# Weights and projection stages of an attention layer merged into one block, partition maxima by transposes, first attention operands loaded inside it

## Chip, cores and metric

The kernel runs on one core of a Trainium2 chip. The metric is the device time of one execution in microseconds, as the median of several runs.

## What is computed

X has shape (2, 2048, 512). The reference, cut to its core:

```python
xn = _layernorm(X)
s = attention(xn)              # its own layer norm with ln_g, ln_b; 16 heads of 32, causal softmax, then Wo, bo
h = square(relu(xn @ ternary(w_fc).T))              # 1280 hidden columns
g = silu(h @ ternary(w_proj).T)
out = X + s * g
# ternary(w): a = max(mean(|w|), 1e-5); a * (+1 where w > 0.7a, -1 where w < -0.7a, else 0)
```

## The kernel before

build() runs three blocks one after the other; each has one program for each engine, and an engine enters the next block only when all have left the last. The order on each engine is written by hand, and semaphores tie the engines together.

weights_block (L66) prepares the weights. For each of Wq, Wk, Wv, VectorE multiplies the rows by the layer norm's gain (L225) and takes the absolute maximum of each partition (L227); GpSimd takes the maximum over partitions (partition_all_reduce, L166); VectorE makes a power-of-two scale of it (scales, L205 to L213); ScalarE writes an f16 head of the scaled weights (L173) and VectorE an f16 tail (L219). Wo goes the same way without the gain. TensorE multiplies the layer norm's bias into the weights as passes of one column (L280, f32, each matmul in two passes), and later the output bias (L295). For w_fc and w_proj ScalarE sums absolute values (L180), VectorE compares with the threshold (L255, L256), TensorE transposes the ternary result in 20 banks (L307), ScalarE copies them out (L195). SP loads five short vectors as columns (L133) behind the first three weights, and X's first tiles (L142) only when Wq and Wk are used up.

project_block (L389) goes over 8 groups of 512 rows (4 chunks of each of the 2 batches; u is the batch). A group has 12 items (PJ_PER), four for each of Q, K, V. An item is 12 matmuls of 512 columns into one of four PSUM banks pjs (L683): head by head, head by tail and tail by head over four slices. ScalarE takes it out (L579, or L584 for V), GpSimd makes an f16 head (L553), VectorE the tail (L638), SP stores both to qk_dram (L506). Ahead of its items each group needs VectorE's statistics and first norm (L597 to L618), GpSimd's powers and second norm xn2 (L527, L529, L539), and eight transpose units, "f" of xn and "a" of xn2, each four f32 transposes into a ring of four banks tps (L658) with a head by ScalarE (L566) and a tail by VectorE (L625). These run one group ahead, behind items 3 to 10. In the last group, instead of units, the first 48 rounds of score maxima (PRE; 128 queries by up to 512 keys each) run behind the items: SP loads queries and keys from qk_dram into unused buffers (L500, L501), TensorE multiplies (L370), VectorE takes maxima (L378, L380).

attend_block (L807) starts with loads of queries, keys, maxima rows, values and tokens (L940 to L950), memsets of constants in the key buffer kb on GpSimd and VectorE (L1225, L1229, L1334), two transposes of the maxima (L1025), and then goes over attention items with rounds of maxima (L1019), scores (L1005), weighted sums (L1041) and feed-forward work (L1090, L1106) woven in.

## Time and profile before

| | us |
|---|---|
| median of 3 runs | 1717.8 (1716.2 to 1721.3) |
| the profiled execution | 1716.4 |
| its span | 1714.6 |
| PE busy | 1609.1 (94%) |
| VectorE busy | 1113.5 (65%) |
| GpSimd busy | 1079.9 (63%) |
| ScalarE busy | 929.2 (54%) |

A profile shows one execution. PE is TensorE, DVE VectorE, ACT ScalarE, POOL GpSimd, SPq the queue on which SP issues DMAs, PEld TensorE's weight loads. L12 is line 12 of the kernel. An idle time is given with what ended it. The clock is the granted clock of TensorE, 1.00 for 2.4 GHz and 0.50 for 1.2 GHz; ahead of its first record, at 48 us, it shows 1.00 whatever it was.

### The profile page before, as it was taken

The page shows a single profiled execution, that of the slowest core. Times are in us where ns is not written, and L with a number is a line of the kernel's source. Part 1 is how long each engine was busy: PE and PEld are TensorE (multiplying, and loading weights), DVE is VectorE, ACT ScalarE, POOL GpSimd, SP SyncE. Part 2 cuts the span into 40 slices and gives each one's busy share as a digit, 9 for nine tenths or more (in the row PEclk, how much of TensorE's full clock was granted, in tenths as well). Part 3 has the DMA queues.
Part 4 walks back from the last instruction along what each step waited for, and adds up shares of the span by engine and source line. Part 5 has one row for each costly group of instructions (what it writes and reads, how often), then busy time and mean ns, then how long its engine had stood idle before and what let it go on. Part 6 is the DMA issues. An engine that isn't in the chain of part 4 may idle for free.

```text
span 1714.6 us, 29864 instructions
## 1 busy us (share of the span) xinstructions
PE 1609.1 (94%) x10924; PEld 748.7 (44%) x10924; DVE 1113.5 (65%) x2429; ACT 929.2 (54%) x1917; POOL 1079.9 (63%) x585
## 2 busy tenths in 40 slices
PE   5599999776999999999999999999999999999986
PEld 5455555332444444444344444444444444343433
DVE  6644454255977877787787778677777777675122
ACT  3433333213666667576666757575666566564640
POOL 1132223103679488578948857895879587987956
PEclk9899999988999999999999999999999999999998
DMA  7144454517001210310121032105122322212225
GB/s 276 38 139 143 140 173 133 144 50 178 29 29 38 75 41 27 106 36 29 38 75 41 26 106 87 48 32 161 53 66 81 93 78 66 75 38 63 81 80 184
DMA packets 122436, 145.43 MB, mean 85 GB/s; under 512 B 11329, under 2 KB 88641, under 8 KB 122305
## 3 DMA queue, kind: packets, MB, share of 16 engines
q1 hardware_dynamic: 122304, 143.70, 27.6%
q8 instruction: 81, 1.33, 0.3%
q14 instruction: 51, 0.41, 0.1%
HBM read 85.73 MB, written 57.67 MB: 84 GB/s over the span
## 4 chain that ended last, share of the span: by engine, by line
PE 56%; POOL 16%; issue 2%; DVE 2%; DMA 1%; ACT 1%; SPq 0%; POOLq 0%; ACTq 0%
POOL acc L1242 13%; PE o_ps L1041 12%; PE mx_ps L370 11%; PE st_ps L1005 11%; PE ff_ps L1106 7%; PE ff_ps L1090 5%; PE mx_ps L1059 4%; PE mx_ps L1075 3%; PE st_ps L1008 2%; PE mx_ps L1055 1%; DVE mx L380 1%; POOL o L1253 1%; POOL y L1262 1%; POOL s_tl L1248 1%; DMA qc<-qk_split 1%
## 5 line engine op out<-in xcount | busy, mean ns | idle before, releaser
L1169 ACT ACTIVATE w<-st_ps 128x512 f32<-128x512 f32 (+1 forms) x1152 | 595.9, 571 | 400.8 <-PE st_ps L1005 220.8
L1242 POOL TENSOR_TENSOR acc<-acc,w 128x2048 f32<-128x2048 f32 x136 | 616.5, 4533 | 5.0
L380 DVE TENSOR_REDUCE mx<-mx_ps 128x1 f32<-128x512 f32 x752 | 502.7, 685 | 132.3 <-PE mx_ps L370 124.4
L370 PE MATMUL mx_ps<-kb,qc 96*128 96x512 f16 (+2 forms) x1232 | 422.0, 352 | 13.7 <-DMA qc<-qk_split 12.1
L1005 PE MATMUL st_ps<-qc,kb 98*128 98x512 f16 (+3 forms) x1280 | 354.4, 350 | 12.8 <-ACT w L1169 12.4
L1041 PE MATMUL o_ps<-w,vq 128*32 128x512 f32 (+3 forms) x2560 | 294.9, 542 | 0.0
L378 DVE CUSTOM_DVE_ANT_0 mx_ps<-mx_ps,mask_qk 128x128 f32<-128x128 f32 x480 | 235.8, 495 | 54.7 <-PE mx_ps L370 52.1
L1248 POOL TENSOR_TENSOR s_tl<-q,s_hd 128x256 f16<-128x256 f32 x160 | 107.4, 673 | 229.5 <-ACT s_hd L1198 229.4
L370 PEld LDWEIGHTS mx_ps<-kb,qc 96*128 96x128 f16 x1232 | 117.4, 97 | 223.5 <-DVE mx L380 68.7
L1005 PEld LDWEIGHTS st_ps<-qc,kb 98*128 98x128 f16 x1280 | 118.2, 98 | 166.7 <-ACT w L1169 97.1
L1090 PE MATMUL ff_ps<-xf,fc_T 128*128 128x256 f16 x1280 | 188.7, 272 | 0.0
L1090 PEld LDWEIGHTS ff_ps<-xf,fc_T 128*128 128x128 f16 x1280 | 122.9, 97 | 54.0 <-issue 0.6
L1242 POOL TENSOR_TENSOR acc<-w 128x2048 f32<-128x2048 f32 x24 | 108.8, 4533 | 54.7 <-PE mx_ps L1059 42.8
L553 POOL TENSOR_SCALAR qk_head<-qk 128x512 f16<-128x512 f32 x64 | 44.0, 695 | 134.9 <-DMA qk_split<-qk_tail 75.4
L579 ACT ACTIVATE qk<-pjs,qk_bias,unscale 128x512 f32<-128x512 f32 x64 | 49.8, 779 | 145.5 <-PE pjs L683 145.5
L1106 PE MATMUL ff_ps<-proj_T,s_hd 128*128 128x512 f16 x320 | 121.4, 379 | 5.1 <-POOL s_tl L1248 5.1
L1106 PE MATMUL ff_ps<-proj_T,s_tl 128*128 128x512 f16 x320 | 121.0, 378 | 0.0
L638 DVE TENSOR_TENSOR qk_tail<-qk,qk_head 128x512 f16<-128x512 f32 x64 | 49.1, 785 | 109.1 <-POOL qk_head L553 109.1
L1317 DVE RECIPROCAL den<-den 128x128 f32<-128x128 f32 x128 | 118.5, 937 | 0.0
L683 PE MATMUL pjs<-a_head,w_head 128*128 128x512 f16 x256 | 98.7, 386 | 1.9 <-DVE a_tail L625 1.9
L683 PE MATMUL pjs<-a_tail,w_head 128*128 128x512 f16 x256 | 98.8, 386 | 0.0
L1041 PEld LDWEIGHTS o_ps<-w,vq 128*32 128x32 f32 x2560 | 53.8, 108 | 102.3 <-issue 84.1
(148 smaller groups left out, 1961.9 us busy)
## 6 DMA issues: line engine op xcount, KB each, us to landing
xin<-in_L_attn_X SPq DMA_DIRECT2D x8, 1024.0 KB, 6.5
qk_split<-qk_head SPq DMA_DIRECT2D x64, 128.0 KB
qk_split<-qk_tail SPq DMA_DIRECT2D x64, 128.0 KB
v_split<-v SPq DMA_DIRECT2D x32, 256.0 KB, 5.7
qc<-qk_split SPq DMA_DIRECT2D x32, 256.0 KB, 3.8
kb<-qk_split SPq DMA_DIRECT2D x8, 1024.0 KB, 8.7
vq<-v_split SPq DMA_DIRECT2D x16, 512.0 KB, 7.2
xf<-xf_split SPq DMA_DIRECT2D x16, 512.0 KB, 3.4
```

What stands on the lines that cost most here:

```text
L370: return nc.tensor.matmul(bank[:, 0:w], q[0:96, h, i * P:(i + 1) * P], k[0:96, h, 0:w], start=True, stop=True)
L378: return nc.vector.tensor_tensor_reduce(bank[:, 0:w], bank[:, 0:w], kept["mask_qk"][:, G - w:G], 1.0, -BIG, ALU.add, ALU.max, mx[:, k % 2, ...
L380: return nc.vector.tensor_reduce(mx[:, k % 2, c, JT * h + i:JT * h + i + 1], bank[:, 0:w], AX.X, ALU.max)
L683: last = nc.tensor.matmul(pjs[:, i % RING], a, b, start=(k == 0 and n == 0), stop=(k == KT - 1 and n == 2))
L1005: last = nc.tensor.matmul(to, kb[0:98, u % 2, h, key * P:(key + 1) * P], qc[0:98, k % Q_RING, h, q0:G], start=True, stop=not diagonal)
L1041: last = nc.tensor.matmul(o_ps[d, q0:G], vq[:, key, d], w32[:, n % W_RING, h, at:at + G - q0], start=(key == 0), stop=(key == JT * g + JT ...
L1090: last = nc.tensor.matmul(ff_ps[:, 0:FT], kept["fc_T"][:, k, m * P:(m + 1) * P], xf[:, t, k], start=(k == 0 and t == 0), stop=(k == KT - 1 ...
L1106: last = nc.tensor.matmul(ff_ps[:], w[:, m, t * P:(t + 1) * P], kept["proj_T"][:, m], start=(m == 0 and w is s_hd), stop=(m == HT - 1 and ...
L1169: nc.scalar.activation(w32[:, n % W_RING, h, 0:cols], st_ps[:, (HQ * n + h) % 3, 0:cols], ACT.Exp, scale=SCALE).then_inc(s_exp, 1)
L1242: nc.gpsimd.tensor_tensor(acc[:], first[:], w32[:, n % W_RING], ALU.add).then_inc(s_add, 1)
L1248: nc.gpsimd.tensor_tensor(s_tl[:, m], q32[:, m % 2], s_hd[:, m], ALU.subtract).then_inc(s_sl, 1)
L1317: nc.vector.reciprocal(den[:, k % 2, c], den[:, k % 2, c]).then_inc(s_rec, 1)
```

## The change

weights_block and project_block become one front_block, and each piece of weights work gets a place in the queues by hand, written as conditions on the group g and the item i.

- SP loads the five vectors as 20 contiguous rows (transposed by TensorE), then X of group 0, Wq, Wk, Wv, X of group 1, Wo. w_fc is loaded in group 0 ahead of store 6, w_proj in group 2.
- The gain is applied by ScalarE. The maximum over partitions is a broadcast of the column, a transpose on TensorE ("g") and a reduction on VectorE.
- Everything that TensorE writes for others except the projection items, that is vectors "v", biases "b", maxima "g", units "x", sums "sum", ternary banks "w", output bias "o", rounds "r" and maxima rows "m", takes turns on the four banks tps in the fixed order FRONT. A turn waits until the one four before it has been read.
- Group 0's first item needs only the four "a" units and Wq; its four "f" units come behind items 4 to 7. An item still waits until the bank of four items before has been read; its matmuls go part by part (head by head, tail, weight tail) instead of slice by slice. Later groups' units come behind items 2 to 9, group 1's in pairs behind items 8 to 11.
- The head, tail, maximum and scale of K, V and O, the sums, comparisons and ternary banks lie in groups 0 to 4. kb and qc, attention's key and query buffers, are now allocated in build(), and until group 4 they hold raw weights.
- The 48 rounds are spread over groups 5, 6 and 7 (10, 16 and 22) and read kb and qc, which SP loads in group 4 (item 7) and group 7 (item 2). GpSimd writes the constants in eight memsets ahead of its heads of group 5. The maxima rows are stored at the block's end. attend_block begins without those loads, memsets and transposes.
- The loop over chunks is unrolled.

The diff's core; statistics, normalise, scales, tails, heads and comparisons keep their operations.

```diff
+def group_units(g):
+    if g == 0:
+        return [("x", 0, "a", j) for j in range(JT)] + [("x", 0, "f", j) for j in range(JT)]
+    return [("x", g, part, j) for j in range(JT) for part in ("f", "a")]
...
+def rounds_after(g, i):
+    quota = [0] * (PJ_PER * GROUPS)
+    for n in range(4, PJ_PER):
+        quota[PJ_PER * (GROUPS - 3) + n] = 2 if n in (7, 11) else 1
+    for n in range(PJ_PER):
+        quota[PJ_PER * (GROUPS - 2) + n] = 2 if n % 3 == 2 else 1
+    for n in range(8):
+        quota[PJ_PER * (GROUPS - 1) + n] = 3 if n < 6 else 2
+    done = sum(quota[:PJ_PER * g + i])
+    return range(done, done + quota[PJ_PER * g + i])
...
+def turns_after(g, i):
+    turns = []
+    if g == 0:
+        if i == 1:
+            turns.append(("g", K))
+        if i == 2:
+            turns += [("b", K, 0), ("b", K, 1)]
+        if i == 4:
+            turns.append(("g", V))
+        if i == 5:
+            turns += [("b", V, 0), ("b", V, 1)]
+        if 4 <= i < 8:
+            turns.append(group_units(0)[i])
+        if i >= 8:
+            turns += group_units(1)[2 * (i - 8):2 * (i - 7)]
+    elif g + 1 < GROUPS and 0 <= i - AFTER < 2 * JT:
+        turns.append(group_units(g + 1)[i - AFTER])
+    if (g, i) == (1, 2):
+        turns.append(("g", O))
+    if (g, i) in ((1, 8), (3, 3)):
+        turns.append(("sum", g // 2))
+    if g == 2 and 1 <= i <= 10:
+        turns.append(("w", i - 1))
+    if g == 3 and i >= 8:
+        turns.append(("w", i + 2))
+    if g == 4 and i < 6:
+        turns.append(("w", 14 + i))
+    if (g, i) == (3, 10):
+        turns.append(("o", 0))
+    if g == GROUPS - 1 and i in (9, 10):
+        turns.append(("m", i - 9))
+    return turns + [("r", r) for r in rounds_after(g, i)]
+FRONT = [("v", 0), ("b", Q, 0)] + group_units(0)[0:2] + [("g", Q)] + group_units(0)[2:JT] + [("b", Q, 1)] + [t for g in range(GROUPS) for i in range(PJ_PER) for t in turns_after(g, i)]
+AT = {what: e for e, what in enumerate(FRONT)}
+UNIT = {what: n for n, what in enumerate(t for t in FRONT if t[0] == "x")}
+OTHER = {what: n for n, what in enumerate(t for t in FRONT if t[0] not in ("x", "w"))}
...
+                for n, v in enumerate((ln_g, ln_b, bq, bk, bv)):
+                    sp.dma_start(vec_rows[KT * n:KT * (n + 1)], v.rearrange("(k p) -> k p", p=P)).then_inc(ld_vec, 16)
+                load_x(0)
+                load_w(Q, wq)
+                load_w(K, wk)
+                load_w(V, wv)
+                load_x(1)
+                load_w(O, wo)
+                sp.dma_start(bo_row[:], bo.rearrange("(a n) -> a n", a=1).to_broadcast([P, D])).then_inc(ld_bo, 16)
+                for g in range(GROUPS):
...
+                        if (g, i) == (GROUPS - 4, 7):
+                            sp.wait_ge(s_tern, 4)
+                            sp.wait_ge(s_tp, AT["w", 19] + 1)
+                            for r in range(RING):
+                                sp.wait_ge(st_qk[r], 32 * 3 * QK_PER // RING)
+                            load_quad_keys(sp, qk_dram, 0, slice(0, 2 * G), kb[:, 0, :, 0:2 * G], ld_first)
+                            for k in range(2):
+                                load_quad_queries(sp, qk_dram, 0, slice(k * G, (k + 1) * G), qc[:, k], ld_first)
+                        if (g, i) == (GROUPS - 1, 2):
+                            for r in range(RING):
+                                sp.wait_ge(st_qk[r], 32 * (GROUPS - 1) * QK_PER // RING)
+                            load_quad_queries(sp, qk_dram, 0, slice(2 * G, 3 * G), qc[:, 2], ld_rest)
+                            load_quad_keys(sp, qk_dram, 0, slice(2 * G, S), kb[:, 0, :, 2 * G:S], ld_rest)
...
+                for k in range(2):
+                    sp.wait_ge(s_tr, OTHER["m", k] + 1)
+                    for t in range(2):
+                        sp.dma_start(qc[96 + t:97 + t, k].rearrange("a h (i c) -> a (h i) c", i=JT), m_rows[:, k, t]).then_inc(ld_rows, 16)
...
+                        if g == GROUPS - 3:
+                            if i == 0:
+                                pool.wait_ge(s_tern, 4)
+                                pool.wait_ge(s_tp, AT["w", 19] + 1)
+                                pool.wait_ge(s_xn2, JT * (g + 2))
+                            else:
+                                pool.wait_ge(s_ph, QK_PER * g + i)
+                            nc.gpsimd.memset(kb[96:98, i // HQ, i % HQ], 256.0).then_inc(s_set, 1)
+                            pool.wait_ge(s_set, i + 1)
...
+                gain(Q, gained[:, 0])
+                gain(K, gained[:, 1])
+                for unit in group_units(0)[0:JT]:
+                    head(unit)
+                weight_head(Q, gained[:, 0], w_head[:, Q])
+                act.wait_ge(s_wt, KT)
+                gain(V, gained[:, 0])
...
+                        if (g, i) == (0, 1):
+                            weight_head(K, gained[:, 1], w_head[:, K])
+                        if (g, i) == (0, 5):
+                            weight_head(V, gained[:, 0], w_head[:, V])
+                        if (g, i) == (1, 3):
+                            weight_head(O, raw[:, O], kept["wo_head"][:])
+                        for what in turns_after(g, i):
+                            if what[0] == "x":
+                                head(what)
+                            if what[0] == "w":
+                                ternary_out(what[1])
+                        if (g, i) in ((1, 4), (2, 11)):
+                            absolute_sum(g // 2)
...
+                def whole_maximum(m, src):
+                    nc.vector.tensor_reduce(amax[:, m:m + 1], src, AX.XY, ALU.max, apply_absolute_value=True).then_inc(s_amax, 1)
+                    dve.wait_ge(s_amax, m + 1)
+                    nc.vector.tensor_copy(peak[:], amax[:, m:m + 1].to_broadcast([P, P])).then_inc(s_peak, 1)
+                def scales(m):
+                    e, c = AT["g", m], slice(m, m + 1)
+                    dve.wait_ge(s_tp, e + 1)
+                    nc.vector.tensor_reduce(gmax[:, c], tps[:, e % RING, 0:P], AX.X, ALU.max).then_inc(s_tr, 1)
...
+                dve.wait_ge(s_tp, AT["v", 0] + 1)
+                nc.vector.tensor_copy(vecs[:].rearrange("p v k -> p (v k)"), tps[:, AT["v", 0] % RING, 0:5 * KT]).then_inc(s_tr, 1)
+                statistics(0)
+                normalise(0)
+                dve.wait_ge(s_tr, 1)
+                bias(Q, 0)
+                dve.wait_ge(s_gain, KT)
+                whole_maximum(Q, gained[:, 0])
+                scales(Q)
+                for unit in group_units(0)[0:JT]:
+                    tail(unit)
+                bias(Q, 1)
+                weight_tail(Q, gained[:, 0], w_head[:, Q], w_tail[:, Q])
+                dve.wait_ge(s_gain, 2 * KT)
+                whole_maximum(K, gained[:, 1])
+                for g in range(GROUPS):
+                    if g > 0 and g + 1 < GROUPS:
+                        statistics(g + 1)
...
+                        if (g, i) == (0, 1):
+                            scales(K)
                         if i < QK_PER:
+                            qk_split(g, i)
+                        if (g, i) == (0, 1):
+                            weight_tail(K, gained[:, 1], w_head[:, K], w_tail[:, K])
+                        if (g, i) == (0, 2):
+                            dve.wait_ge(s_gain, 3 * KT)
+                            whole_maximum(V, gained[:, 0])
+                        if (g, i) == (0, 4):
+                            scales(V)
+                        if (g, i) == (0, 3):
+                            statistics(1)
+                        if (g, i) == (0, 6):
+                            weight_tail(V, gained[:, 0], w_head[:, V], w_tail[:, V])
+                        if (g, i) == (1, 1):
+                            dve.wait_ge(ld_w[O], 16)
+                            whole_maximum(O, raw[:, O])
+                        if (g, i) == (1, 2):
+                            scales(O)
+                        if (g, i) == (1, 5):
+                            weight_tail(O, raw[:, O], kept["wo_head"], kept["wo_tail"])
...
+                        if (g, i) == (GROUPS - 1, 8):
+                            dve.wait_ge(s_tr, OTHER["r", PRE - 1] + 1)
+                            for k in range(2):
+                                nc.vector.tensor_reduce(mm[:, k], mx[:, k, 0:k + 1].rearrange("p c e -> p e c"), AX.X, ALU.max).then_inc(s_mm, 1)
...
+                        if (g, i) == (0, 7):
+                            normalise(1)
+                        if (g, i) == (1, 0):
+                            dve.wait_ge(s_tr, OTHER["b", V, 1] + 1)
+                            nc.vector.tensor_copy(vb_wide[:], vb[:].rearrange("p (k a) -> p k a", a=1).to_broadcast([P, KT, P])).then_inc(s_vbw, 1)
+                        if (g, i) in ((1, 9), (3, 4)):
+                            above(g // 2)
+                        if (g, i) in ((1, 11), (3, 6)):
+                            below(g // 2)
+                        if (g, i) == (3, 8):
+                            output_constants()
...
+                def turn(what):
+                    e = AT[what]
+                    if e >= RING:
+                        old = FRONT[e - RING]
+                        if old[0] == "x":
+                            pe.wait_ge(s_tt, UNIT[old] + 1)
+                        elif old[0] == "w":
+                            pe.wait_ge(s_tc, old[1] + 1)
+                        else:
+                            pe.wait_ge(s_tr, OTHER[old] + 1)
+                    return tps[:, e % RING]
...
+                def item(g, i):
+                    I, u = PJ_PER * g + i, g % 2
+                    if I >= RING:
+                        pe.wait_ge(s_pa, I + 1 - RING)
+                    m, mt = divmod(i, KT)
+                    a_units = max(UNIT[t] for t in group_units(g) if t[2] == "a") + 1
+                    if i == 0:
+                        pe.wait_ge(s_th, a_units)
+                    ws = slice(mt * P, (mt + 1) * P)
+                    for part in range(3):
+                        if i == 0 and part == 1:
+                            pe.wait_ge(s_tt, a_units)
+                        for k in range(KT):
+                            if g == 0 and mt == 0 and part == 0:
+                                pe.wait_ge(s_wh, m * KT + k + 1)
+                            if g == 0 and mt == 0 and part == 2:
+                                pe.wait_ge(s_wt, m * KT + k + 1)
+                            a, w = a_tail if part == 1 else a_head, w_tail if part == 2 else w_head
+                            pair = (w[:, m, k, ws], a[:, u, k]) if m < V else (a[:, u, k, ws], w[:, m, k])
+                            last = nc.tensor.matmul(pjs[:, i % RING], *pair, start=(part == 0 and k == 0), stop=(part == 2 and k == KT - 1))
+                    last.then_inc(s_pj, 1)
...
+                pe.wait_ge(s_ones, 6)
+                pe.wait_ge(ld_vec, 80)
+                nc.tensor.transpose(turn(("v", 0))[:, 0:5 * KT], vec_rows[:], kept["ident32"][0:5 * KT, 0:5 * KT]).then_inc(s_tp, 1)
+                pe.wait_ge(s_tr, 1)
+                bias(Q, 0)
+                for unit in group_units(0)[0:2]:
+                    transpose_unit(unit)
+                whole_maximum(Q)
+                for unit in group_units(0)[2:JT]:
+                    transpose_unit(unit)
+                bias(Q, 1)
+                for g in range(GROUPS):
                     for i in range(PJ_PER):
+                        item(g, i)
...
-                load_queries(0)
-                load_keys(0)
-                load_queries(2)
-                load_queries(1)
-                store_rows(0)
-                store_rows(1)
+                load_queries(3)
                 load_values(0, 0)
-                load_queries(3)
                 load_tokens(0)
                 load_values(0, 1)
                 load_queries(4)
...
```

## Rows read from the trace of the kernel before

**Rows 1.** The page, part 1: engine, busy us (share of the span) xinstructions.

```profile
PE 1609.1 (94%) x10924; PEld 748.7 (44%) x10924; DVE 1113.5 (65%) x2429; ACT 929.2 (54%) x1917; POOL 1079.9 (63%) x585
```

**Rows 2.** Windows by stage: from:to and length, busy us of each engine (xinstructions), clock, DMA.

```profile
13.30:60.30 47.00, 37.50 (x268) 33.83 (x268) 40.18 (x60) 27.14 (x28) 3.77 (x4) 0.96 0.49 184
60.30:79.00 18.70, 6.08 (x33) 5.31 (x34) 10.73 (x25) 4.45 (x8) 5.09 (x6) 0.63 0.00 0
79.00:322.00 243.00, 243.00 (x1237) 125.34 (x1238) 115.99 (x224) 87.59 (x140) 72.26 (x98) 1.00 0.47 146
322.00:391.00 69.00, 46.36 (x189) 18.84 (x186) 29.48 (x88) 8.61 (x12) 4.96 (x8) 0.88 0.31 89
```

**Rows 3.** Timeline, end of the front: start us, us, engine, what, [idle before <- releaser].

```profile
388.04 0.60 ACT L584 ACTIVATE v<-pjs 128x512 f32<-128x512 f32 x1 [3.08 <-PE pjs L683]
...
391.15 3.51 POOL L1225 MEMSET kb<- 2x4096 f16 x1 [20.30 <-POOLq L462]
...
403.87 0.61 PE L370 MATMUL mx_ps<-kb,qc 96*128 96x512 f16 x1 [12.07 <-DMA qc<-qk_split]
```

**Rows 4.** Timeline, the weights stage and the first norms.

```profile
13.30 13.81 PE L280 MATMUL w_bias<-vectors,xin 128*128 128x1 f32 x64 [13.30 <-DMA vectors<-in_L_attn_bv]
...
17.41 0.69 POOL L166 PARTITION_ALL_REDUCE gmax<-amax  x1 [13.21 <-DVE amax L227]
...
18.89 2.29 DVE L227 TENSOR_REDUCE amax<-w_gained 128x1 f32<-128x2048 f32 x1
...
38.35 5.14 PE L295 MATMUL w_obias<-wo_raw,v_bias_wide 128*128 128x512 f32 x8 [1.34 <-DVE v_bias_wide L244]
...
39.63 4.45 ACT L180 ACTIVATE pr_gt<-w_proj_raw 128x5120 f16<-128x5120 f32 x1
...
61.19 2.47 DVE L597 BATCH_NORM_STATS2 st<-xin 128x6 f32<-128x512 f32 x4 [4.99 <-SPq L483]
...
68.75 0.55 DVE L610 TENSOR_SCALAR xn<-xin,mv,r 128x512 f32<-128x512 f32 x1 [4.35 <-POOL r L527]
...
71.42 2.71 POOL L539 TENSOR_SCALAR xn<-xn,r 128x512 f32<-128x512 f32 x4 [0.26 <-POOL r L529]
...
78.99 0.39 PE L683 MATMUL pjs<-a_head,w_head 128*128 128x512 f16 x1 [1.86 <-DVE a_tail L625]
```

**Rows 5.** DMA issues up to 130 us: KB each, median us to landing.

```profile
xin<-in_L_attn_Wq SPq DMA_DIRECT2D x1, 1024.0 KB, 5.4
...
wv_raw<-in_L_attn_Wv SPq DMA_DIRECT2D x1, 1024.0 KB, 10.1
```

**Rows 6.** Timeline of a steady group.

```profile
112.47 2.46 DVE L597 BATCH_NORM_STATS2 st<-xin 128x6 f32<-128x512 f32 x4
...
121.54 0.78 ACT L579 ACTIVATE qk<-pjs,qk_bias,unscale 128x512 f32<-128x512 f32 x1 [1.81 <-PE pjs L683]
...
122.15 2.23 POOL L553 TENSOR_SCALAR qk_head<-qk 128x512 f16<-128x512 f32 x3
...
124.13 0.78 ACT L579 ACTIVATE qk<-pjs,qk_bias,unscale 128x512 f32<-128x512 f32 x1 [1.81 <-PE pjs L683]
...
126.02 0.69 DVE L638 TENSOR_TENSOR qk_tail<-qk,qk_head 128x512 f16<-128x512 f32 x1 [0.51 <-POOL qk_head L553]
...
127.16 0.78 ACT L579 ACTIVATE qk<-pjs,qk_bias,unscale 128x512 f32<-128x512 f32 x1 [1.76 <-PE pjs L683]
```

**Rows 7.** Windows of 5 us in the last group, PE alone, then clock and DMA.

```profile
355.00:360.00 5.00, 4.23 (x13) 0.66 0.17 52
```

**Rows 8.** Waits of PE from 322.5 to 404 us: total, times, longest.

```profile
PE tps L370 <- DVE mx L378: 8.9, 4, 2.3
PE tps L370 <- DMA f_tail<-qk_split: 8.6, 1, 8.6
```

**Rows 9.** DMA issues from 300 to 405 us: KB each, median us to landing.

```profile
v_split<-v SPq DMA_DIRECT2D x8, 256.0 KB, 2.2
```

**Rows 10.** The page, part 5: the heads on GpSimd.

```profile
L553 POOL TENSOR_SCALAR qk_head<-qk 128x512 f16<-128x512 f32 x64 | 44.0, 695 | 134.9 <-DMA qk_split<-qk_tail 75.4
```

816 lines of the change are left out of this document (351 added, 465 removed).

## The prediction

> **What bounds the kernel now.** I read four views, in this order. First the page: TensorE is busy for 94% of the span [rows 1], so what can be won lies in the few stretches where it isn't. Second the table by stage [rows 2]. From 79.0 to 322 us PE is busy all the time, but the weights stage gives it 37.50 us of work in 47.00, the stretch from 60.30 to 79.00 only 6.08 in 18.70, and the last projection group 46.36 in 69.00. Third the order of time at the end of the front part [rows 3] and at its start [rows 4]: who waits for whom. Fourth a steady group [rows 6] and the last group's waits [rows 8]. A reader should see in them that project_block's middle is bound by PE alone, and that what lies before and behind it is bound by chains through in-order queues.
>
> Attention begins with its first round of maxima at 403.87 us [rows 3]. Behind that point the change leaves the same instructions in the same order, so I take the 1311 us behind it as they are, and forecast only the time of that first round. The profiled execution took 1716.4 us (span 1714.6), 1.5 under the median of the runs, 1717.8; the difference that I work out is taken off that median.
>
> **The start: first item at 79.0 us before, 26.0 after.** Now the column vectors hold everything back until 13.30 us [rows 4], and X is loaded only once the query and key weights are used up. The change loads 20 contiguous rows ahead of X. With five issues of some 0.5 us, then X and Wq, and landings as now (5.4 us for the first MB, 10.1 for the third, so about 2.4 for each further one [rows 5]), X is there at about 8.7 and Wq at 11. From the first statistics at 61.19 to the end of the last xn2 at 74.13 (71.42 + 2.71) the chain took 12.9 us, 4.35 of it VectorE's wait for GpSimd's first power [rows 4]. I keep that: xn2 is done at 21.6. Beside it VectorE, free at 18.8, takes the maximum of Wq (2.29 [rows 4]) to 21.2, PE transposes it, six small operations of about 0.2 give the scale at 22.9, and the heads of Wq start at 23.4. The second half of the query bias is 16 passes at 13.81 / 64 = 0.216 us [rows 4], 3.5 us on PE behind the last transpose at 22.5. So item 0 starts at 26.0.
>
> The maximum over partitions costs little either way: GpSimd takes 0.69 us for one [rows 4], and a transpose and a reduction I bound by 0.2 and 1.0. I take 0.5; the price is in the order, since it now sits in PE's and VectorE's queues.
>
> **PE's work between item 0 and the last item: 301.5 us.** ScalarE's starts at 121.54, 124.13 and 127.16 [rows 6] show an item of 12 matmuls as 2.59 us, and one with a transpose unit as 3.03, so 0.44 for the unit and 2.59 / 12 = 0.216 for a matmul of 512 columns. 96 items are 248.6; 60 units (four now stand ahead of item 0) 25.8. The 20 ternary banks have eight matmuls of 128 columns, a quarter of 0.216 each: 8.6. The 48 rounds have the columns of 36 full ones: 7.7. Biases of K and V are 64 passes, seen only at 0.216 (13.8 us), and at half of it if the clock is up between projection items: I take 6.9. The output bias took 5.14 [rows 4]; eight passes at twice 0.216 are 3.4, and the 1.7 between is what a start at the lower clock costs. I take 3.4, and 0.5 for small transposes.
>
> **Stalls that the new order brings: 32 us (bounds 12 and 55).** The weights work, 40 us on VectorE and 27 on ScalarE, moves into groups 0 to 3, where these engines have room (115.99 and 87.59 of 243 us [rows 2]). What counts is the order in their queues.
> - Group 0, 9.4 us. Item 0 runs at the lower clock and waits for the tail of Wq, 1.9. Behind the two bias blocks, passes of one column, the next item may be cold: I take one of two, 1.7. VectorE normalises group 1 only after split 7, and GpSimd makes xn2 only after its eighth head: its first tile is ready 5.3 us behind item 7 (1.4 for ScalarE and the head, 0.7 split, 0.5 xn, 0.6, 1.1 power, 0.75 xn2 and handshakes), PE is there 2.2 sooner; it also waited 1.0 for xn, and is cold then, 1.7. The last head before group 1 takes 0.9.
> - Group 1, 9.0 us. PE's turn for the maximum of Wo stands behind item 2, 8.2 us into the group. Its input comes from VectorE behind statistics and norms of group 2, split 0, the wide bias, split 1 and the maximum. Statistics at 112.47 to GpSimd's first head at 122.15 is 9.7 us [rows 6]; with 0.7 ahead, 0.6 for the head, 0.7 + 0.4 + 0.7 (a split is 0.69 [rows 6]) and 2.4 for the maximum that is 15.2. PE waits 7.1 us, items 3 to 11 queued behind it, and ScalarE and VectorE get nothing new. A cold restart makes it 9, rounded.
> - Groups 2 to 4, 1.5 us. ScalarE's sums (4.45 us [rows 4]) and VectorE's comparisons lie beside items that have four banks in hand. Without that cover each would cost up to 4.5.
> - Group 5, 5.0 us. GpSimd's memsets, 3.51 for half a buffer [rows 3], become eight of about 1.75 ahead of its heads: 2.4 us a head where an item has 3.2. The heads begin 9.7 us into the group, so the first rounds, each four banks behind a tail, wait 1.6, 2.5 and 0.9.
> - Group 6, 6.7 us. The second round after item 2 needs the bank of the round after item 0, which VectorE reads behind statistics and norms: 13.0 us against 8.7, so 4.3, then cold, 1.7, and 0.7 later.
> - Group 7, 0.5 us. With three rounds an item, four banks suffice: the one needed was filled an item back or two.
>
> In sum 301.5 + 32 = 333.5 us from item 0 to the end of item 95, where now it is 309.0 (79.0 [rows 4] to 388.0 [rows 3]). The groups become 24.5 us longer, since they take in the weights work, and lose some 30 of waits and cold items in the last one, 8.6 of them the wait for operands [rows 8], where the mean clock is 0.88 [rows 2] and goes down to 0.66 [rows 7].
>
> **The end.** Now from 388.0 to 403.87: 15.9 us, 12.07 of them for queries and keys [rows 3]. After: the value tile, 0.6, its store, 0.5, four stores of maxima rows, 2.5, a landing of 2 to 2.5 (a value store landed in 2.2 [rows 9]) and the change of block, 0.4: 6.5 us. Values and tokens are then issued within 3 us and land 9 us later; their first users came 10 and 12 us behind the first round. That cover is thin; without it 2 us more.
>
> SP's queue: the loads for attention (six issues of 0.65) stand ahead of one pair of stores in group 4, and weights loads of 2.5 MB ahead of others in groups 0 and 2. GpSimd already waits 75.4 us for stores [rows 10] and PE doesn't notice; I take nothing, with 4 as the other bound.
>
> First round: 26.0 + 333.5 + 6.5 = 366.0 against 403.9, so 37.9 less. Forecast 1717.8 - 37.9 = 1679.9, say 1680.
>
> **Rivals.**
> 1. Fewer stalls: the handshakes overlap better than a walk from queue to queue shows, and no restart is cold; 12 of the 32 us. For it: from 79.0 to 322 us PE never waits, with similar chains. Against it: the wait in group 1 is plain arithmetic. 1660.
> 2. More stalls: chains that I took as hidden come through (the sums, stores that hold up heads, both items behind the biases). 22 us more: 1702.
> 3. The early start isn't reached, because the vectors still come as late as now, 13.3 us and not 6: item 0 at 33. 1687.
> 4. Slower. Four banks now serve tiles, ternary blocks, rounds and maxima in one fixed order. Now PE waits up to 2.3 us for a bank in the last group [rows 8]. If each of the 28 items with rounds in groups 5 to 7 waits so, and half of them restart cold, 3 us each, that is 84 us where I count 12: 72 more, 1752. It decides from (37.9 + 12) / 28 = 1.8 us an item. For it: the clock of 0.66 [rows 7]. Against it: now there are four to five rounds an item, and after at most three.
>
> The Trainium skill, "TensorE: Matmul & The Clock Gate", section "A second HAM failure mode: psum-queue depth-cycling", says that a kernel which cycles through PSUM banks can idle so often between its bursts that the clock swings and throughput falls. The trace agrees for the last group [rows 7]. By that rule rival 4 would hold; by the count of rounds to banks it doesn't.
>
> **How the numbers follow.** Forecast 0.50, rival 1 0.20, rival 2 0.17, rival 3 0.06, rival 4 0.04; 0.03 that gains and losses cancel. The forecast's own stretch is 1669 to 1691; with rivals 1 to 3 at their values 1658 to 1702. About 0.3% (5 us) is what a measurement of this kernel can tell from no change. All cases but the last two are faster by more: faster 0.93, same 0.03, slower 0.04.
>
> **What would show it.** Right: the first projection matmul near 26 us; a wait of PE for the maximum of Wo near 7 us in group 1, and one for a round in group 6 near 4; the last item ending near 360, attention's first round near 366, and from there 1311 us to the end. Wrong: PE runs through group 1 without a wait (rival 1), many waits of 2 us with a clock below 0.8 from 240 us on (rival 4), or more than 1315 us behind the first round.

## The result and the profile after

| | before | after |
|---|---|---|
| median of the runs | 1719.55 us (1716.17 to 1722.26) | 1676.35 us (1675.66 to 1680.24) |
| profiled execution, its span | 1716.4, 1714.6 | 1675.66, 1673.9 |
| first attention round | 403.87 | 361.99 |

The ratio is 0.975 (95% interval 0.9729 to 0.9771): 43 us less. The profiled executions differ by 40.7 us, of which 41.9 are gained ahead of attention's first round; 1.2 are given back behind it. Timed again on another occasion, the changed kernel took 1677.67 us beside 1718.79, and attention's first round began at 363.00: one execution differs from another by about 1 us there.

The page's first line of after, TensorE and the others; it answers to [rows 1].

```profile
PE 1605.2 (96%) x10929; PEld 741.9 (44%) x10929; DVE 1106.6 (66%) x2441; ACT 937.5 (56%) x1941; POOL 1082.3 (65%) x587
```

PE has 4 us less to do and 37 us less to idle in. The order of time at the start of after (start, us, engine, line, operation, count, and in brackets the idle time before it and what ended it) answers to [rows 4]:

```profile
0.74 0.39 SPq L275 DMA_DIRECT2D vec_rows<-in_L_attn_ln_g  x1
...
2.50 0.41 SPq L262 DMA_DIRECT2D xin<-in_L_attn_X  x1
...
10.64 5.26 ACT L399 ACTIVATE qc<-kb,vectors 128x512 f32<-128x512 f32 x8 [4.80 <-DMA kb<-in_L_attn_Wq]
...
12.17 0.55 DVE L492 TENSOR_SCALAR xn<-xin,mv,r 128x512 f32<-128x512 f32 x1 [1.15 <-POOL r L355]
14.69 2.70 POOL L365 TENSOR_SCALAR xn<-xn,r 128x512 f32<-128x512 f32 x4
...
20.90 3.41 PE L693 MATMUL tps<-vectors,kb 128*128 128x1 f32 x16
...
21.64 0.71 ACT L404 ACTIVATE w_head<-qc,scale 128x512 f16<-128x512 f32 x1
...
24.18 1.87 PE L747 MATMUL pjs<-a_head,w_head 128*128 128x512 f16 x4
```

The five vectors are issued in 1.7 us, xn2 is done at 17.4, and item 0 starts at 24.18. VectorE waits 1.15 us for the first power (of the variance, made by GpSimd; every norm needs one), where before it waited 4.35 [rows 4].

The stretches from the first matmul of item 0 to the last one of item 95, one line for each group (length, busy time and count of PE, PEld, DVE, ACT, POOL, then clock, DMA share, GB/s):

```profile
24.18:79.38 55.20, 50.80 (x260) 28.72 (x260) 33.42 (x68) 22.14 (x37) 10.13 (x14) 0.91 0.36 118
79.38:124.18 44.80, 37.56 (x180) 18.71 (x181) 27.98 (x52) 18.47 (x25) 10.36 (x14) 0.92 0.39 116
124.18:163.98 39.80, 39.23 (x257) 22.20 (x256) 22.06 (x43) 17.49 (x30) 11.74 (x15) 1.00 0.57 202
163.98:203.97 39.99, 39.99 (x220) 21.25 (x218) 21.81 (x38) 18.45 (x26) 12.71 (x13) 1.00 0.40 133
203.97:241.22 37.25, 37.25 (x227) 20.52 (x225) 17.38 (x39) 15.66 (x27) 10.63 (x15) 1.00 0.56 168
241.22:278.36 37.14, 36.18 (x188) 18.52 (x187) 16.64 (x39) 12.50 (x20) 23.85 (x22) 1.00 0.47 158
278.36:321.06 42.70, 39.06 (x195) 19.61 (x193) 23.94 (x60) 12.59 (x21) 10.34 (x14) 0.96 0.31 99
321.06:356.81 35.75, 35.70 (x170) 16.07 (x168) 19.45 (x50) 8.52 (x12) 4.94 (x8) 1.00 0.50 149
sum 332.63, PE 315.77 PEld 165.60 DVE 182.68 ACT 125.81 POOL 94.69; mean PE 39.47 PEld 20.70 DVE 22.83 ACT 15.73 POOL 11.84
```

PE idles 332.6 - 315.8 = 16.9 us here. Groups 2 to 4 have the ternary banks and the output bias beside their items and hardly wait. The last group is 35.75 long, with next to no idle time; before, from its first item to the last value tile at 388.04 [rows 3], this line answers to it:

```profile
321.01:388.04 67.03, 47.35 (x193) 19.32 (x191) 29.48 (x88) 8.62 (x13) 4.96 (x8) 0.87 0.32 91
```

What is left of waiting stands almost all in groups 0, 1 and 6, and the table of PE's waits from 0 to 365 us names it (us in total, times, longest):

```profile
PE tps L700 <- DVE peak L504: 7.2, 1, 7.2
PE tps L693 <- DMA kb<-in_L_attn_Wq: 6.5, 1, 6.5
PE mx_ps L106 <- PEq L255: 5.2, 1, 5.2
...
PE tps L106 <- DVE mx L114: 3.6, 1, 3.6
PE tps L685 <- POOL xn L365: 3.2, 2, 2.0
PE tps L685 <- DVE xn L492: 1.5, 1, 1.5
```

The first is PE's turn for the maximum of Wo, in group 1; the fourth shown is the second round behind item 2 of group 6. How both look in PE's order of time, with group 0's bias block of K ahead of them and the end of the front block behind:

```profile
33.92 3.63 PE L693 MATMUL tps<-vectors,kb 128*128 128x1 f32 x32
37.41 1.10 PE L747 MATMUL pjs<-a_head,w_head 128*128 128x512 f16 x4
38.31 1.91 PE L747 MATMUL pjs<-a_tail,w_head 128*128 128x512 f16 x4
...
94.98 0.48 PE L700 MATMUL tps<-ident,peak 128*128 128x128 f32 x1 [7.24 <-DVE peak L504]
95.25 1.91 PE L747 MATMUL pjs<-a_head,w_head 128*128 128x512 f16 x4
...
290.81 0.39 PE L106 MATMUL tps<-kb,qc 96*128 96x256 f16 x1 [3.64 <-DVE mx L114]
290.99 1.91 PE L747 MATMUL pjs<-a_head,w_head 128*128 128x512 f16 x4
...
361.99 1.12 PE L106 MATMUL mx_ps<-kb,qc 96*128 96x512 f16 x3 [5.18 <-PEq L255]
```

Four matmuls of 512 columns take 1.03 us at 2.4 GHz and 1.91 at 1.2 (the records overlap a little): behind both waits PE is at the lower clock. Behind the bias block shown (32 passes of one column, 3.63 us) the first four matmuls still run at the higher clock and the next eight at the lower; behind the block of V slow matmuls follow too. Attention's first round answers to the 12.07 us for operands in [rows 3]: it now waits 5.18 us, for PE's own entry into the block.

### The profile page after: what moved, and what is told of

Read it like the earlier page. It is cut to its first block, busy times and chain, and to the rows that moved or that the text cites. A ratio compares the mean times of both kernels' runs of the same rounds, so it can differ in the third digit from the quotient of the medians.

```text
span 1673.9 us, 29031 instructions
## 1 busy us (share of the span) xinstructions
PE 1605.2 (96%) x10929; PEld 741.9 (44%) x10929; DVE 1106.6 (66%) x2441; ACT 937.5 (56%) x1941; POOL 1082.3 (65%) x587
## 4 chain that ended last, share of the span: by engine, by line
PE 58%; POOL 16%; issue 2%; DVE 2%; DMA 1%; ACT 0%; SPq 0%; POOLq 0%; ACTq 0%
POOL acc L1330 13%; PE o_ps L1136 12%; PE mx_ps L106 11%; PE st_ps L1100 11%; PE ff_ps L1201 7%; PE ff_ps L1185 6%; PE mx_ps L1154 5%; PE mx_ps L1170 3%; PE st_ps L1103 2%; PE mx_ps L1150 1%; DVE mx L116 1%; POOL o L1341 1%; POOL s_tl L1336 1%; DMA gt<-gate 1%; POOL y L1350 1%
## 5 line engine op out<-in xcount | busy, mean ns | idle before, releaser
L1103 PE MATMUL st_ps<-mask_kq,identb 128*128 128x128 bf16 x512 | 96.8, 221 | 0.0
L1411 DVE SCALAR_TENSOR_TENSOR y<-mx_ps,out_scale,out_bias 128x512 f32<-128x512 f32 x32 | 23.9, 748 | 109.4 <-PE mx_ps L1170 98.7
```

Source lines behind the costliest of these rows:

```text
L1103: last = nc.tensor.matmul(to[:, 0:P], kept["identb"][:], kept["mask_kq"][:], start=False, stop=True)
```

## The experiments

All twelve runs, with the time, the ratio to the kernel before that ran beside it, and the start of attention's first round in the profiled execution:

| kernel | us | ratio (95%) | first round |
|---|---|---|---|
| the changed kernel again | 1677.67 | 0.9757 (0.9742 to 0.9771) | 363.00 |
| maximum of Wo later | 1668.37 | 0.9705 (0.9686 to 0.9725) | 354.79 |
| rounds of group 6 later | 1674.26 | 0.9741 (0.9724 to 0.9759) | 358.47 |
| bias blocks in halves | 1674.55 | 0.9741 (0.9725 to 0.9758) | 359.71 |
| these three together | 1661.20 | 0.9656 (0.9641 to 0.9671) | 345.78 |
| maxima on GpSimd | 1705.50 | 0.9922 (0.9904 to 0.9939) | 388.62 |
| before, with one GpSimd operation more | 1714.79 | 0.9983 (0.9972 to 0.9993) | 401.30 |
| rounds in the last group | 1685.81 | 0.9810 (0.9791 to 0.9828) | 370.13 |
| operands loaded again | 1689.15 | 0.9833 (0.9817 to 0.9850) | 375.01 |
| vectors as columns, first | 1677.77 | 0.9770 (0.9752 to 0.9789) | 362.97 |
| vectors as rows, behind | 1683.66 | 0.9800 (0.9783 to 0.9817) | 368.30 |
| vectors as columns, behind | 1684.47 | 0.9803 (0.9787 to 0.9820) | 368.96 |

The intervals of "rounds of group 6 later", "bias blocks in halves" and "vectors as columns, first" overlap those of the changed kernel. By their times alone these three can't be told from it; what is said of them rests on the traces.

**The wait for the maximum of Wo.** Its turn, scale and head move four items down, its tail three.

```diff
-    if (g, i) == (1, 2):
+    if (g, i) == (1, 6):
         turns.append(("g", O))
```

> The changed kernel with one piece moved: TensorE's turn for the maximum of Wo stands behind item 6 of group 1 and not behind item 2; its scale follows there, its head behind item 7, its tail behind split 8. VectorE's maximum itself stays where it was. Theory A (TensorE waits 7.2 us there because the turn stands ahead of its input in two in-order queues, and restarts at the lower clock): the wait goes, and 1.7 us of slow matmuls with it, so the last item ends 8.9 us sooner and the time falls from 1676 to about 1667.5. Rival (VectorE's queue is what is short in group 1, and the wait only shows it): the same 7 us come back as waits behind items 6 to 11 or at the start of group 2, and the time stays within 2 us of 1676.

Measured: 8.0 us less than the changed kernel. The wait of 7.2 is gone and no other in group 1 takes its place. In group 2 one for the tail of an "f" unit came up:

```profile
PE tps L685 <- DVE f_tail L551: 2.0, 1, 2.0
```

The stall was nothing but the place of the turn in PE's queue. The first round came 7.2 us earlier, not 8.9: the slow restart went with the wait, but this wait of 2.0 came up, and group 0, which the edit doesn't touch, took 1.3 us longer in this execution, where PE was at the lower clock for longer.

**The round in group 6.** Items 0 to 2 get no rounds, 3 and 4 one, 5 to 11 two each.

```diff
-    for n in range(PJ_PER):
-        quota[PJ_PER * (GROUPS - 2) + n] = 2 if n % 3 == 2 else 1
+    for n in range(3, PJ_PER):
+        quota[PJ_PER * (GROUPS - 2) + n] = 1 if n < 5 else 2
```

> The changed kernel with the 16 rounds of group 6 placed behind items 3 to 11 (one behind items 3 and 4, two behind the others) instead of behind all twelve. Theory A (the second round behind item 2 waits 3.6 us for the bank that VectorE empties only behind the statistics and norms of group 7): that wait and its slow restart go, about 5 us less, 1671; two rounds and a unit behind one item leave waits of at most 0.5 us. Rival (four banks are too few for rounds and units together): with two rounds behind each of items 5 to 9 next to a unit, waits of about 1 us appear at each of them and the time stays or rises, 1676 to 1680.

Measured: the first round 3.5 us earlier, the median 2.1 us lower. The wait of 3.64 for VectorE's maximum is gone with its slow restart, and one of 1.22 for a tail came up at 298.05 us:

```profile
298.05 0.28 PE L106 MATMUL tps<-kb,qc 96*128 96x256 f16 x1 [1.22 <-DVE f_tail L551]
298.17 1.03 PE L747 MATMUL pjs<-a_head,w_head 128*128 128x512 f16 x4
```

Behind that shorter wait the matmuls go at the higher clock.

**The bias blocks.** The two halves of each block stand behind two items (1 and 2, 4 and 5) instead of one.

```diff
         if i == 1:
-            turns.append(("g", K))
+            turns += [("g", K), ("b", K, 0)]
         if i == 2:
-            turns += [("b", K, 0), ("b", K, 1)]
+            turns.append(("b", K, 1))
```

> The changed kernel with the two halves of the bias of K behind items 1 and 2 and those of V behind items 4 and 5, where both halves stood behind item 2 and item 5. TensorE's work is the same, but its one-column passes come in blocks of 1.7 us between items and not of 3.5. Theory (3.5 us of one-column passes let the clock fall, and the items behind both blocks started at 1.2 GHz: matmuls of 0.427 us for 3.4 us): no slow matmuls behind them, 1.7 us less for each, so 3.4 us less if nothing else is late, 1673. Rival (the clock falls with the share of such passes and not with their length): the slow matmuls stay, 1676.

Measured: no item behind a half is slow (second and third row; the same for all four):

```profile
30.76 1.84 PE L693 MATMUL tps<-vectors,kb 128*128 128x1 f32 x16
32.47 1.02 PE L747 MATMUL pjs<-a_head,w_head 128*128 128x512 f16 x4
33.33 1.03 PE L747 MATMUL pjs<-a_tail,w_head 128*128 128x512 f16 x4
```

Group 0 ends 2.6 us sooner, the first round begins 2.3 sooner, where I expected 3.4. The items behind the blocks gained 1.7 us each. Elsewhere the time that PE spent at the lower clock differed from the first execution, by up to 1.5 us at a place and in both directions: group 6 became 1.2 us longer, behind a wait of the same length (3.7).

The other runs show how far this holds. Ten executions have the blocks whole, 20 blocks: behind 17 slow matmuls follow, at once or a few matmuls later, and behind three none do. One of the three is in the changed kernel itself, timed again:

```profile
34.79 3.63 PE L693 MATMUL tps<-vectors,kb 128*128 128x1 f32 x32
38.28 1.02 PE L747 MATMUL pjs<-a_head,w_head 128*128 128x512 f16 x4
```

The others are the first blocks of the two versions with vectors behind three loads. Only in these three executions had PE been at the lower clock until into item 1. Two executions have halves (this one and the three moves together), and behind none of the eight halves are there slow matmuls. So the halves do what they should, but what they save differs from execution to execution.

**All three together**, with the tail of Wo behind item 9 of group 2, so that the 2.0 us don't come up. The rival here: the other engines need PE's stalls to catch up.

> Three moves at once: the turn for the maximum of Wo behind item 6 of group 1, with its tail behind item 9 of group 2; the rounds of group 6 behind its items 3 to 11; each bias block in two halves behind two items. Theory A, each stall is a chain of its own and each gain is kept: the first attention round comes 7.2 + 2.0 (the wait for a tail that came up in group 2 is avoided) + 3.5 + 2.3 = 15.0 us earlier than the changed kernel's 362.0, at 347.0, and the time is 1661.4. Rival, the gains overlap, because PE's stalls gave the other engines time to catch up, and without them the next chain becomes late: no more than the largest of the gains and half of the others, 7.2 + 3.9 = 11.1, so 351 and 1665.5, with a new wait of PE of 2 us or more in groups 1 to 3.

Measured: 1661.20 us and 345.78 for the first round, 16.2 earlier than in the changed kernel. No wait of over 1.5 us is left between item 0 and the end but one of 2.0 for xn2 in group 0; from the first round to the end it takes 1312.0 us, as after the change. The gains add up (15.0 expected), the theory of separate chains held, and this version beats the changed kernel by 15 us, by 16.5 where both were timed on the same occasion.

**The maxima on GpSimd**, as the kernel before has them, in the new order. The four turns of PE go.

```diff
+                def reduce_all(m):
+                    pool.wait_ge(s_amax, m + 1)
+                    nc.gpsimd.partition_all_reduce(gmax[:, m:m + 1], amax[:, m:m + 1], P, RMAX).then_inc(s_peak, 1)
```

> The changed kernel, but with the maximum over partitions on GpSimd again (one all-reduce each for Wq, Wk, Wv, Wo, in its queue behind the xn2 of group 0, ahead of heads 0 and 3 of group 0 and ahead of head 2 of group 1); TensorE's turns and VectorE's broadcast and reduction for it are gone. Theory A (the maximum's price is its place in TensorE's queue, not the operation): the wait of 7.2 us in group 1 goes with its slow restart, 8.9 us less; at the start the scale of Wq comes as soon or up to 1 us sooner; about 1667. Theory B (GpSimd pays some 3 us whenever it changes between the all-reduce and the power, as the 4.35 us wait for the first power in the kernel before hints, against 1.15 us without all-reduces): the first power behind an all-reduce starts 3 us late, here those of groups 1, 2 and 3; norms come 3 us later there, and with the scale of Wq 3 us late the gain is 3 to 6 us, 1670 to 1673.

Both theories missed, by 32 us and more. GpSimd's order of time:

```profile
14.63 2.71 POOL L359 TENSOR_SCALAR xn<-xn,r 128x512 f32<-128x512 f32 x4
25.88 0.38 POOL L363 PARTITION_ALL_REDUCE gmax<-amax  x1 [8.54 <-issue]
36.64 0.35 POOL L363 PARTITION_ALL_REDUCE gmax<-amax  x1 [10.38 <-DVE amax L503]
44.56 1.20 POOL L390 TENSOR_SCALAR qk_head<-qk 128x512 f16<-128x512 f32 x2 [7.57 <-issue]
...
56.97 0.38 POOL L363 PARTITION_ALL_REDUCE gmax<-amax  x1 [5.83 <-issue]
```

An all-reduce itself is 0.35 to 0.38 us. Between it and an ordinary operation on either side lie 5.83 to 8.54 us in which GpSimd waits for nothing that the profile shows; between two all-reduces (the third row) there are only the 10.38 us that the input needed. PE pays: three waits for tails that depend on it, 19.0 us in total, and two more of 8.9 and 4.6, where the changed kernel has 7.2. The first round comes 26.6 us later than after the change. Part of that is the place in GpSimd's queue: the second all-reduce holds up the heads behind it for the 10.38 us until its input is there. No run separates the two.

**The same in the kernel before.** If the standstill is real, it lies there between the fourth all-reduce and the first power, and one tiny ordinary operation behind the all-reduces would pay for it in idle time.

```diff
                     nc.gpsimd.partition_all_reduce(gmax[:, m:m + 1], amax[:, m:m + 1], P, RMAX).then_inc(s_gmax, 1)
+                nc.gpsimd.tensor_scalar(turned[:], amax[:], 1.0, 0.0, ALU.mult, ALU.add)
```

> The kernel before with one instruction more: behind its four all-reduces in the weights block, GpSimd makes one ordinary operation on 128x4 elements, whose result nobody reads. Put in since the run with the maxima on GpSimd showed 7.5 to 8.5 us in which GpSimd stood still at every change between all-reduce and ordinary work, with nothing to wait for. Theory (in the kernel before that change falls at the start of the projection block, 60.3 us, where 7.4 us of it end at the first power at 67.66, though its input was ready at 64.4): with the ordinary operation put at 36.7 us the change is over by 44.5, VectorE's wait for the first power falls from 4.35 to 1.15 us, the first projection item starts at 75.8 and not at 79.0, and the span is 3.2 us shorter, 1714.6 against 1717.8. Rival (the first power of a kernel is slow in itself): the wait stays at 4.35 us and the time at 1717.8.

Measured: 3.3 us faster than the kernel before. GpSimd's rows, and VectorE's wait that was 4.35 [rows 4]:

```profile
34.44 2.38 POOL L167 PARTITION_ALL_REDUCE gmax<-amax  x1 [8.02 <-DVE amax L237]
45.52 0.19 POOL L168 TENSOR_SCALAR turned<-amax 128x4 f32<-128x4 f32 x1 [8.70 <-issue]
65.45 1.06 POOL L529 TENSOR_TENSOR r<-var,half 128x4 f32<-128x4 f32 x1 [19.75 <-DVE var L605]
...
66.55 0.55 DVE L612 TENSOR_SCALAR xn<-xin,mv,r 128x512 f32<-128x512 f32 x1 [1.18 <-POOL r L529]
```

So 3.2 of the 4.35 us were the change from all-reduce to ordinary work. The row of the kernel before shows why no more of it could:

```profile
67.66 1.05 POOL L527 TENSOR_TENSOR r<-var,half 128x4 f32<-128x4 f32 x1 [30.92 <-issue]
```

The input was ready at 64.4, so the power started 3.3 us late. From the block's start at 60.3 there are 7.4 us, about as much as one change takes, and VectorE's statistics hid the first 4.1 of them. That the change began only then, and not in the long idle time before, fits this and what I had expected; the records don't show its beginning. Item 0 started at 77.07, 1.9 us earlier and not 3.2, since in this execution the statistics began 1.0 later (62.16 against 61.19).

**Rounds in the last group**, as before, with operands loaded in group 4 as in the changed kernel: all 48 behind items 1 to 10 of group 7.

```diff
+    for n in range(1, 11):
+        quota[PJ_PER * (GROUPS - 1) + n] = PRE * n // 10 - PRE * (n - 1) // 10
```

> The changed kernel with all 48 rounds of maxima in the last group again, 4 or 5 behind each of items 1 to 10, as in the kernel before; their operands are still loaded in group 4, and the two maxima rows are transposed behind item 11. It tells the two parts of the last group's gain apart. Theory A (four banks and four to five rounds an item make TensorE wait for VectorE, up to 2.3 us an item with slow restarts): groups 5 and 6 lose 4 us of rounds and 5 of waits, the last group grows from 36 to about 58 us (the 66.8 of before without 8.6 of wait for operands); time about 1676 + 22 - 9 = 1689. Rival B (the wait for operands was the whole loss): the last group takes about 40 us, time about 1671.

Measured: 1685.81, 9.5 us slower than the changed kernel; the first round is 8.1 us later. A window around group 7, whose items run from 308.86 to 364.78, and then PE's waits for banks:

```profile
308.00:366.00 58.00, 47.12 (x199) 19.63 (x197) 30.48 (x94) 9.21 (x13) 4.96 (x8) 0.91 0.33 98
```

```profile
PE tps L106 <- DVE mx L114: 8.0, 6, 2.2
...
PE tps L106 <- DVE mx L116: 1.9, 2, 1.6
```

With 4.8 rounds an item there are eight waits for banks, up to 2.2 us as in [rows 8], and the mean clock falls to 0.91. This is the case that rival 4 describes, at a count of rounds that the changed kernel doesn't reach: with at most three an item its clock is 1.00 in groups 5 and 7.

**Operands loaded again.** attend_block begins with the same query and key loads as before, and its first round waits for them.

```diff
+                load_quad_queries(sp, qk_dram, 0, slice(0, G), qc[:, 0], ld_again)
+                load_quad_keys(sp, qk_dram, 0, slice(0, S), kb[:, 0], ld_again)
```

> The changed kernel, but the attention block loads the keys of the first four heads and queries 0 to 2 again at its start (eight transfers), and its first round waits for them, as in the kernel before. It prices the early load alone, with everything else as changed. Theory: from the block's start to the first round there were 12.7 us before (391.15 to 403.87) and 0.05 now; so 12 us come back, and behind it nothing is given back, since values and tokens are queued behind the same transfers as before: 1676 + 12 = 1688. Rival (the first items have slack for late operands, and the loads for group 3 and the values that now come sooner had been waited for anyway): 6 us or less, 1682.

Measured: 12.8 us slower than the changed kernel, the first round 13.0 later.

```profile
375.01 1.14 PE L106 MATMUL mx_ps<-kb,qc 96*128 96x512 f16 x3 [18.12 <-DMA qc<-qk_split]
```

Of PE's 18.12 us here 5.18 stand in the changed kernel too. Nothing else hid the rest.

**The vectors, form and place.** Two forms (20 contiguous rows, or columns) at two places (first, or behind three loads of 1 MB).

```diff
                 load_x(0)
                 load_w(Q, wq)
                 load_w(K, wk)
+                for n, v in enumerate((ln_g, ln_b, bq, bk, bv)):
+                    sp.dma_start(vec_rows[KT * n:KT * (n + 1)], v.rearrange("(k p) -> k p", p=P)).then_inc(ld_vec, 16)
```

> The changed kernel, but the five short vectors are loaded as columns, as in the kernel before, ahead of X, Wq and the rest; TensorE's transpose of the rows is an empty one. Theory (what starts the kernel is when X lands, and SP's queue sets that): the five loads hold SP for 9 to 10.5 us and not 1.7, X is issued at about 11.5 and not 2.5, statistics start 8.8 us later, and the first item at 33 and not 24.2; time 1676 + 9 = 1685. Rival (the chain of Wq's scale, not X, sets the first item, and X's part has slack): less than 5 us later, since all loads land together at the full rate; 1681 or below.

> The five vectors stay contiguous rows, but are loaded behind three 1 MB loads (X, Wq, Wk) as in the kernel before. Theory A, what counts is the place in SP's queue: their issues take as long as there, 0.85 to 2.44 us each (8.8 us for five, from about 2.2 us on), the vectors land near 13.3, ScalarE's first gain, at 10.64 now, waits for them and starts 2.8 us later, and so does item 0: 27.0 instead of 24.2; the time becomes 1679. Rival, the form counts: rows are issued in some 0.3 us each wherever they stand, are there at about 6, and everything else comes 1.7 us earlier, item 0 at 22.5, the time 1674.7.

> The five vectors loaded as columns (as in the kernel before) and behind X, Wq and Wk. Both theories: issues of 0.85 to 2.44 us each, 8.8 us in all, item 0 near 27.0, 1679 us. If the place alone counts, this and the kernel with rows at the same place differ by under 1 us in the start of item 0; if the form counts as well, this one is later by 2 us or more.

Measured: columns placed first are issued in 0.45 to 0.51 us each, not in 1.8 to 2.1 as I expected, and cost nothing that can be told from the changed kernel (1677.77). The rival had the number (1681 or below), though not for its reason. The statistics started 1.0 us later (8.93), but item 0 came even at 23.39, as PE was at the higher clock for part of the bias. Rows behind three loads, SP's queue and PE's first operation, then the same of columns:

```profile
2.33 1.07 SPq L278 DMA_DIRECT2D vec_rows<-in_L_attn_ln_g  x1
3.44 0.26 SPq L278 DMA_DIRECT2D vec_rows<-in_L_attn_ln_b  x1
...
12.81 0.26 PE L752 MATMUL tps<-ident,vec_rows 20*128 20x20 f32 x1 [12.81 <-DMA vec_rows<-in_L_attn_bv]
```

```profile
3.15 2.10 SPq L279 DMA_DIRECT2D vectors<-in_L_attn_ln_b  x1
...
13.35 0.45 PE L754 MATMUL tps<-ident 128*128 128x128 f32 x1 [13.35 <-DMA vectors<-in_L_attn_bv]
```

My theory of the place had the end right and the way wrong. Rows are issued fast there too (four of five in 0.26 to 0.33 us, all by 4.8), but they still land at 12.81; columns are issued until 11.4 and land at 13.35. So the place sets when the vectors are there. SP is held long (9.1 us for five) only by columns behind the large loads. Item 0 starts at 29.43 with rows, 5.25 us later than in the changed kernel and 2.4 later than I expected: VectorE's copy of the vectors stands ahead of its statistics, so the norm waits as well. The first round is 6.3 us later, and with columns 7.0.

## Why the prediction was right, and where it wasn't

**As a whole.** Forecast 1680 with a range of 1658 to 1702, measured 1676.35. The mechanism was the forecast's: gain ahead of attention's first round, nothing behind it (1311.9 us from there, I took 1311). 41.9 us were gained up to the first round, where I had 37.9. The experiments price the early operands, the spread rounds, the vectors' place and the maxima; what the merging of the two blocks is worth by itself no run shows.

**The start, 26.0 forecast, 24.18 measured.** The step that failed is "I keep that", VectorE's 4.35 us for the first power: it was 1.15, since no all-reduce stands ahead of the power any more, as the tiny operation in the kernel before shows. xn2 was done at 17.4 and not 21.6: 3.2 us of that are this wait, and 0.8 that X was there at 7.94 and not 8.7. The head of Wq came at 21.64, where I had 23.4. What then set the start was VectorE's queue: the maximum of Wq, the tails behind it, the bank that they free for the last unit, and 3.41 us of bias passes behind that unit. Wq landed as worked out (10.64, I had 11). Rival 3 (7 us) didn't come; rows placed behind three loads move item 0 by 5.25 us, to 29.43.

**"The maximum over partitions costs little either way."** This step failed most. I compared 0.69 us with 0.5 and put the price in the order. In the new order the maxima by TensorE and VectorE are worth 28 to 29 us over those by GpSimd at the places where I put them (1705.50 against 1677.67 and 1676.35): each change between all-reduce and ordinary work costs GpSimd 5.8 to 8.7 us, and an all-reduce whose input is late holds up its queue. The forecast had taken TensorE's way and so was spared that. Its own 0.5 was too small as well: for Wq the way from the broadcast (16.84) over the transpose (17.52) to the end of the reduction (18.33) took 1.5 us, inside a start that came sooner for the reasons above. The row by which I could have seen GpSimd's price was there: a wait of 4.35 us for a power that takes about 1.1 [rows 4].

**Item 0 to the end of item 95: 333.5 forecast, 332.6 measured.** The sum is closer than its terms.
- Group 0, 31.1 for items, 5.3 for 12 units, 6.9 for biases, 0.5 and 9.4 of stalls are 53.2 us; it took 55.2. The waits are as I had them (1.50 for xn, 2.02 for xn2, 0.88 for the last head; 4.40 in all). Of the two bias blocks I took one to leave the item behind cold (at the lower clock). In the profiled execution both did, 1.7 us each; in the other execution of the same kernel only the second did. The passes themselves took 3.49 us a block up to the next matmul, 0.109 each, as I took them.
- Group 1: 7.24 us for the maximum of Wo where I had 7.1, cold behind it (2.3 us, I had 1.9). Right, shown by the version with the turn moved.
- Groups 2 to 4: 0.6 us of idle time where I had 1.5. The banks, comparisons and sums are hidden. The output bias took 3.65 by its record, where I had 3.4.
- Group 5: 0.96 us of waiting where I had 5.0. This term failed. I let GpSimd's heads begin 9.7 us into the group; but 9.7 is the time from the statistics to the first head, and these start ahead of the group: 1.1 us in the steady group before (112.47, its first item at 113.57), and 3.7 now (237.53 against 241.22), since units now stand behind items 2 to 9. The first head came at 249.01, 7.8 into the group, with a memset ahead of it. The memsets took 1.80 us each, as assumed, and the pace fitted.
- Group 6: 3.64 where I had 4.3, and cold behind it. Right, shown by the version with fewer rounds early on.
- Group 7: 0.05 where I had 0.5.

In sum 16.9 us idle where my stalls held 23.2 of waits; and 315.8 us of PE's busy time, where 301.5 of work and 8.9 for the lower clock (1.9, 1.7 and 1.7 in group 0, 1.9 in group 1, 1.7 in group 6) made 310.4. The two misses, 6.3 and 5.4 us, cancel, and that is luck. In the second are 1.7 for the other bias block, 0.4 for group 1's restart, and 0.6 for the units: 60 of the 0.44 us that I had read are 26.4, not 25.8. The rest, about 2.7, I can't name from the rows.

**The end: 6.5 forecast, 5.2 measured** (356.8 to 361.99). The four stores of maxima rows take 2.50 us as taken and are issued by 360.32; the last landing and the change of block take 1.7 behind that, where I had 2.4 to 2.9. Loading the operands inside the block is worth 12.8 us, shown; spreading the rounds over three groups 9.5, shown.

**The rivals.** Rival 1 (PE runs through group 1) and 2 didn't come. Rival 4, 72 us of waits for banks, didn't either. The Trainium skill, "TensorE: Matmul & The Clock Gate", section "A second HAM failure mode: psum-queue depth-cycling", describes such a swing of the clock where TensorE idles briefly and often while it cycles through PSUM banks. The trace of the version with all rounds in the last group agrees with it (waits of up to 2.2 us, clock 0.91); the changed kernel, with three rounds an item at most, stays out of it (0.05 us idle, clock 1.00 in group 7).

## What to carry to other kernels

Where two blocks are merged, walk each new turn through the queue of the engine that feeds it: two turns placed too early cost 7.2 and 3.6 us plus a cold restart, could be read off before as plain arithmetic, and came back when moved, less what smaller waits took of it. An operation's own duration isn't its price if it changes what the engine does: look for idle time that ends in nothing that the profile shows. An effect of the clock in one execution is worth a look at a second one of the same kernel. Small loads that everything waits for go first in the queue; making them contiguous alone doesn't bring them sooner.

## What the runs showed of the hardware that I had not expected

- In both kernels tried, GpSimd stands still for 5.8 to 8.7 us between a partition all-reduce (itself 0.35 to 0.38 us) and an ordinary operation, in both directions, and not between two all-reduces.
- Passes of one column keep PE busy in the records (3.63 us for 32), yet behind 17 of 20 such blocks matmuls ran at 1.2 GHz, in part after a few at 2.4; behind all eight blocks of 16 (1.84 us) they ran at 2.4.
- After a wait of the same length PE stays at the lower clock for different times: 1.7 us were lost behind the 3.64 in group 6 of the changed kernel, 2.8 with the bias blocks in halves.
- Five small loads as contiguous rows are issued in about 0.3 us each (the first behind large loads took 1.07), with or without large loads ahead, but behind those their data come late: issued by 4.8 us, landed at 12.8.
